# Attention and mixture of experts: three groups of TensorE work of a turn placed together, and the ranks one step earlier

**Trace summary.** One profiled execution on the slowest core, in us unless ns is written; L12 is line 12 of the kernel. 1 busy time (PEld: TensorE's weight loads), 2 busy tenths in 40 slices (PEclk: granted clock), 3 DMA queues, 4 the chain that ended last, 5 costly groups with the idle time before them and its releaser, 6 DMA issues.

```text
span 357.0 us, 10170 instructions
## 1 busy us (share of the span) xinstructions
PE 318.1 (89%) x2157; PEld 241.2 (68%) x2158; DVE 279.7 (78%) x1104; ACT 259.1 (73%) x705; POOL 213.7 (60%) x270
## 2 busy tenths in 40 slices
PE   0888988999999999999979979999999989989950
PEld 0654555566665666666545779999998978979940
DVE  7899999888888888888565677777657885877774
ACT  1458888798999999998856457777776765767840
POOL 1433323667766666665677137777776674776770
PEclk9999999999999999999995999999999998999995
DMA  7869811222676897611222546556677797677744
GB/s 245 209 174 316 285 31 45 79 91 88 204 204 207 241 315 228 207 50 61 78 77 108 146 137 186 182 183 194 208 223 223 257 283 249 207 234 217 215 130 139
DMA packets 45895, 63.84 MB, mean 179 GB/s; under 512 B 9619, under 2 KB 36382, under 8 KB 45856
## 3 DMA queue, kind: packets, MB, share of 16 engines
q1 hardware_dynamic: 37936, 46.07, 44.8%
q0 software_dynamic: 7632, 17.07, 13.0%
q10 hardware_dynamic: 288, 0.26, 0.2%
HBM read 37.93 MB, written 27.53 MB: 183 GB/s over the span
## 4 chain that ended last, share of the span: by engine, by line
PE 59%; DVE 12%; issue 11%; POOL 7%; DMA 7%; ACT 1%; POOLq 1%; DVEq 0%; SPq 0%; ACTq 0%
PE ps L672 13%; PE ps L534 9%; PE ps L557 7%; PE ps L544 6%; PE ps L666 5%; PE ps L509 4%; POOL slots L1294 4%; DVE qrow L788 4%; DMA results<-probs,dest 3%; PE ps L693 3%; PE ps L566 3%; PE ps L690 3%; PE ps L678 2%; PE ps L691 2%; DMA x<-x_in_dram 2%
## 5 line engine op out<-in xcount | busy, mean ns | idle before, releaser
L1346 POOL DMA_INDIRECT results<-probs,dest x95 | 100.2, 1055 | 49.3 <-issue 25.2
L788 DVE TENSOR_REDUCE qrow<-ps 128x4 fp32r<-128x512 f32 x128 | 86.1, 684 | 9.4 <-PE ps L534 8.6
L1294 POOL DMA_INDIRECT slots<-slotrow,pos x64 | 64.6, 1009 | 40.4 <-issue 23.7
L1142 ACT ACTIVATE probs<-ps 128x512 f32<-128x512 f32 x128 | 75.2, 601 | 7.0 <-PE ps L544 6.3
L672 PE MATMUL ps<-guw,probs 128*128 (+1 forms) x380 | 78.6, 330 | 0.0
L534 PE MATMUL ps<-scoring 128*128 128x512 f32 x128 | 59.7, 466 | 4.7 <-DVE qrow L788 3.6
L672 PEld LDWEIGHTS ps<-guw,probs 128*128 128x128 f32 x380 | 60.1, 192 | 0.2 <-ACT probs L1231 0.2
L544 PE MATMUL ps<-scoring 128*128 128x512 f32 x128 | 51.2, 402 | 0.0
L534 PEld LDWEIGHTS ps<-scoring 128*128 128x128 f32 x128 | 23.9, 187 | 38.5 <-DVE qrow L788 25.8
L1058 DVE TENSOR_TENSOR probs<-probs,ps 128x96 f32<-128x96 f32 x95 | 24.0, 253 | 31.0 <-ACT probs L1215 27.1
L1221 ACT COPY probs<-ps 128x256 f32<-128x256 f32 x95 | 35.3, 372 | 13.4 <-PE ps L693 7.9
(11 more groups left out here) (125 smaller groups left out, 623.1 us busy)
## 6 DMA issues: line engine op xcount, KB each, us to landing
krows<-slots SPq DMA_DIRECT2D x95, 132.0 KB
qrow<-results SPq DMA_DIRECT2D x15, 512.0 KB
guw<-gate_up SPq DMA_DIRECT2D x16, 384.0 KB
slots<-cst SPq DMA_DIRECT2D x4, 1056.0 KB, 10.3
dw<-down SPq DMA_DIRECT2D x8, 384.0 KB
krows<-ctx_k SPq DMA_DIRECT2D x4, 512.0 KB, 4.9
x<-x_in_dram SPq DMA_DIRECT2D x4, 512.0 KB, 5.9
xn<-x_by_group SPq DMA_DIRECT2D x16, 128.0 KB, 2.1
```

The lines of the kernel that those rows point to most:

```text
L788: nc.vector.reduce_max(qrow[:, b.slot, q, g, :, 3, 0], max_ps[u % 2].rearrange("p (j t) -> p j t", t=S), AX).then_inc(max_taken, 1)
L1142: nc.scalar.activation(probs[:, h, :], exp_ps[h % 2], ACT.Exp, scale=SCALE).then_inc(exp_taken, 1)
L1294: nc.gpsimd.indirect_dma_start(slots, bass.IndirectOffsetOnAxis(pos[:, b.slot, k:k + 1], 0), slotrow[:, b.slot, :], None).then_inc(scatter ...
L1346: nc.gpsimd.indirect_dma_start(results, bass.IndirectOffsetOnAxis(dest[:, t.slot:t.slot + 1], 0), yout[:, t.slot, :], None, bounds_check=N ...
```

**Timings so far.**

| what | before |
|---|---|
| median of three runs | 358.28 us |
| profiled execution: time, span | 358.88 us, 357.0 us |
| TensorE busy over the span | 318.1 us (89%) |
| TensorE, VectorE, ScalarE, GpSimd busy in the stretch 120 to 168 us | 47.93, 42.22, 43.80, 31.29 us of 48 |
| granted clock in that stretch | 1.00 |
| starts of the first half's values' sums in the chain of waits | 119.81, 129.50, 138.98, 148.41, 157.83, 167.25 us |

**Computes.**

```python
x = x + xattn(layernorm(x), ctx_512, ctx_512)   # 32 query heads, 8 key heads, D = 8, 128 keys
# xattn: softmax(q k^T / sqrt(D)) v
# ffn on h = layernorm(x):
logits = h @ router_w.T; probs = softmax(logits)
rw, sel = top_k(probs, 4); rw = rw / rw.sum(-1)
for gw, uw, dw, e in experts:                    # 32 experts, I = 96
    w_tok = where(sel == e, rw, 0).sum(-1)
    acc = acc + w_tok * ((silu(h @ gw.T) * (h @ uw.T)) @ dw.T)
x = x + acc
```

**Modification.** The ranks go from step 1 to step 0, directly behind the values' sums of the second half. The transposes of the sums (second half) go from step 3 to step 4, the values' sums of the first half from step 5 to step 4, so that both stand with the router's transposes in one group. ScalarE's order follows: `high_part`, `copy_xnt` and `copy_sums` come behind the exponential of step 4. The filling matmuls of the two turns behind the last batch (`BUSY_AT`) get other places and counts.

```diff
-BUSY_AT = {(B, 3): 3, (B, 4): 2, (B, 6): 2, (B + 1, 0): 3, (B + 1, 4): 2, (B + 1, 6): 3}
+BUSY_AT = {(B, 0): 3, (B, 4): 3, (B, 6): 4, (B + 1, 0): 4, (B + 1, 4): 2, (B + 1, 6): 4}
...
                     if u == 0:
                         do(transpose_sums, b.plus(-1), 0)
                         do(sum_values, b.plus(-1), 1)
+                        do(route_rank, b.plus(-3))
                     if u == 1:
                         do(queries_for_exp, b, 1)
-                        do(route_rank, b.plus(-3))
                     if u == 3:
                         do(queries_for_max, b.plus(2), 0)
+                    if u == 4:
                         do(transpose_sums, b.plus(-1), 1)
-                    if u == 4:
                         do(route_transpose, b.plus(-2))
-                    if u == 5:
                         do(sum_values, b, 0)
...
-                        if (b.k, u) == (B, 3):
+                        if (b.k, u) == (B, 0):
                             pe.wait_ge(max_taken, KVH * B)
...
                     if u == 3:
                         do(copy_qmax, b.plus(2), 0)
+                    if u == 4:
                         do(high_part, b.plus(3))
-                    if u == 5:
                         do(copy_xnt, b.plus(-2))
                         do(copy_sums, b, 0)
```

**Forecast.** The loop between TensorE and VectorE through the maxima was taken as the bound: net 0.2 us, with the ranks perhaps 0.3 us per turn, 3 us over about 12 turns. Likeliest 361.2 us, between 355.0 and 364.5.

**Effect.** Run time went up by 2.7%.

The kernel became slower. With the change it takes 366.09 us as the median of four runs (365.71 to 369.23), against 357.66 us for the kernel before, run beside it on the same chips; the ratio of the runs is 1.027, with a 95% interval of 1.0234 to 1.0305. The profiled execution took 365.88 us with a span of 364.0 us, where the one of before had 358.88 and 357.0 us. So the profiles can place 7.0 us, while the medians are 8.4 us apart: the profiled execution of before lay above its median.

What follows compares the result with a forecast made beforehand.

Steps and rivals of the forecast that it cites:

- Slower, through a longer loop: Attention turn: transposes moved behind block 4 fill no wait, so the loop through the maxima grows; slower by over 0.5%: 0.54.
- The transposes and the merged group: Attention loop: TensorE grows 0.46 + 0.22 less 0.2 us, VectorE loses 0.93 and gains 0.64 us; net 0.2 us.
- Two changes between f32 and fp32r saved, one of them on the loop: Merging three f32 groups of the first half removes two changes, 0.4 us of TensorE per turn; one 0.2 us on the loop.
- The faster ending: If VectorE runs far enough ahead that block 4 waits for nothing, 0.4 us in each of 13 turns saved: 353 us.
- The ranks at about 0.1 us: Ranks move ahead of block 1, whose maximum VectorE takes at once; they raise the net from 0.2 to perhaps 0.3 us per turn.
- 3 us over about 12 turns, and nothing elsewhere: Attention stage loses 3 us over about 12 turns; the tail (GpSimd's scatters) and the untouched expert stage get nothing.
- TensorE looks full, but is not the bound: Attention stage: TensorE looks full, VectorE nearly so; the 0.4 us of TensorE time saved per turn is doubted to lie on the path.

**Why the prediction was right on the direction and wrong on the size.**

The main cause: the turn (one batch, with the blocks of scores numbered by its steps) is a loop between TensorE and VectorE through the two buffers of scores, and the change put two groups of TensorE work on it that had stood in VectorE's shadow. The transposes of the sums (0.46 us) had run while TensorE would have waited for the maximum of block 2, and the ranks (0.33 us where they now stand) behind block 1, not ahead of it. With both put back into the changed kernel the turn is 9.58 us, exactly that of before; with the ranks back alone it is 9.81 us, with the transposes back alone 9.80 us, with neither 10.04 us. Each group costs 0.22 to 0.24 us in a turn, with or without the other, and they add up. In the medians they do not add up so neatly: putting the ranks back takes off 1.9 us, putting the transposes back 2.9 us, and both together 6.9 us of 366.09 us, so a part of the time outside the turns goes its own way.

**Slower, through a longer loop: right.** The prediction said that the transposes, put behind block 4, fill nothing, and that the loop through the maxima grows. The trace after shows TensorE idle for 0.47 us ahead of block 4, and with the transposes put back this idle time shrinks from 4.4 us to 0.4 us over 96 us; block 4 starts directly behind the maximum of block 2 even then, with the transposes run in the meantime.

**The transposes and the merged group: 0.2 us in a turn forecast, 0.23 us measured.** This term held as a net, but by luck, as its parts did not. From the start of the maximum ahead of the group to the maximum behind it took 2.92 us before (maximum 3 at 118.34 to maximum 6 at 121.26) and 3.58 us after (maximum 2 at 121.02 to maximum 5 at 124.60): 0.66 us more where 0.5 us was forecast. The rest of the loop must then have given back some 0.43 us (0.66 less the net of 0.23), where the prediction had counted 0.29 us.

**Two changes between f32 and fp32r saved, one of them on the loop: wrong.** The prediction took the 0.43 us of a score block behind the values' sums, against 0.23 us behind fp32r work, for the price of a change from f32 work to fp32r, and counted it behind the transposes too. The runs show it only behind the values' sums, and the change takes none of these away. Behind the transposes of the sums a block took 0.23 us as soon as the maximum it needs was there: at 137.59 us in the kernel before, and behind both groups of transposes when the maximum of block 2 was taken over half of its keys only. So merging the groups had nothing to save there; the longer rows in the kernel before (0.44 and 0.47 us) held waits, as the idle time of 0.17 and 0.20 us ahead of these blocks' weight loads, ended by a maximum, shows. The faster ending that the prediction named, 353 us if block 4 waits for nothing, did not come: block 4 waited, and the two changes were not there to save.

**The ranks at about 0.1 us: mis-sized, 0.22 us.** The prediction itself said that VectorE takes block 1 as soon as it is there, and then priced the ranks at the rest of 0.3 us. The ranks moved alone, in the kernel before, lengthened the turn from 9.58 to 9.80 us. Block 1 ended 0.43 us behind the values' sums without them (124.93 to 125.36) and 0.67 us with them (126.14 to 126.81), and nearly all of these 0.24 us went into the turn.

**3 us over about 12 turns, and nothing elsewhere: too little.** The prediction's own 0.3 us in each of 12 turns would have been 3.6 us, not 3 us. The turn grew by 0.46 us; over ten turns, from the values' sums near 76 us on, that is the 4.65 us seen, and another 1.5 us were lost ahead of them and 0.7 us behind them. Of the 1.5 us, 0.7 us stay with both groups put back, so they are not all the work of these two. The sum of 6.85 us stands against 3 us forecast, and the median of 366.09 us lies above the upper bound of 364.5 us.

**TensorE looks full, but is not the bound: right, and stronger than said.** Before, TensorE was busy for 95.72 of the 96 us from 72 to 168 us. Yet with the maximum of block 2 taken over half of its keys, and no TensorE work changed, the turn of the kernel before fell from 9.58 to 9.43 us and the kernel from 357.4 to 355.27 us. The Trainium skill, page "Perfetto Trace Analysis", section "Identifying the Most-Contended Engine", calls matmul busy time a bad measure of how near to the limit TensorE is, because matmuls are pipelined. The trace agrees that the busy time says little: 99.7% busy, and still 0.15 us in each turn to be had from another engine. What hid it here are short waits ahead of score blocks, which overlapping rows of matmuls cover.

What stays open: with both groups back the median is still 1.9 us above that of before (359.24 against 357.37 us) although the turn is the same. What is left of the change in that kernel are the values' sums in step 4, ScalarE's order and the filling matmuls; which of them it is was not tried, and the profiles of the two kernels, with spans of 356.9 and 357.0 us, do not place it.

**What to carry to other kernels.**

Two engines that hand blocks to each other through two buffers make a loop; work on one of them is free only while the other holds the loop, so before moving a group ask what it now runs beside, and sum the loop, not the engine. A row that is longer at some places than at others may hold a wait: look for a turn, or make a run, in which the thing waited for is early, before taking the difference for the price of a switch. The rows of the weight loads showed the wait here where those of the matmuls did not. Where two moves are made at once, the four kernels with each of them on and off show at once whether their costs add.

**What the runs showed of the hardware that was not expected.**

A block of fp32r scores of 128x512 took 0.43 us behind the f32 values' sums but 0.23 us behind f32 transposes of 128x128. In both kernels the weight load of the block behind the values' sums starts only with the block itself, after 0.86 us of idle time of the weight loads. The profile names a maximum as what ended it, but in the kernel before that maximum had ended 1.1 us earlier (119.62 against 120.72 us), so the cause is not shown.

The same code of the experts took different times: from the first page's landing to the end of the span it was 152.3 us in the changed kernel with both groups back, 152.6 us in the kernel before with the ranks moved alone, 154.9 us in the kernel before, and 155.8 us in the changed kernel with the maximum of block 2 over half of its keys. Each figure is of one execution. A spread of 3.5 us there can hide or feign a difference of some turns' worth; its cause was not looked for.

TensorE's granted clock between 178 and 200 us was 0.77 before and 1.00 after, and the way from the last turns to the first page was no shorter (31.15 us before, 31.84 us after). The filling matmuls alone do not explain this clock: with them as in the changed kernel, but both groups put back, it was 0.77 again, and between 190 and 198 us 0.50, which is the lower of its two levels, 1.2 GHz. Of these three stretches of 22 us TensorE was busy for 18.82, 18.51 and 18.60 us.
